# Attention and a product-key expert layer on one core: TensorE's head and tail work placed one or two units later, and matmuls whose results are not read

**Trace summary.** One profiled execution on the slowest core, in us unless ns is written; L12 is line 12 of the kernel. 1 busy time (PEld: TensorE's weight loads), 2 busy tenths in 40 slices (PEclk: granted clock), 3 DMA queues, 4 the chain that ended last, 5 costly groups with the idle time before them and its releaser, 6 DMA issues.

```text
span 3079.4 us, 104433 instructions
## 1 busy us (share of the span) xinstructions
PE 2648.7 (86%) x39235; PEld 1948.9 (63%) x39235; DVE 2733.0 (89%) x8176; ACT 1882.7 (61%) x3575; POOL 1893.4 (61%) x2194
## 2 busy tenths in 40 slices
PE   4677767777776564799999999999999999999999
PEld 1222332232232243688888888888888888888888
DVE  4989999899998956899999999999999999999996
ACT  5455555555545233667767767767776776676774
POOL 3999888999889901454555555455555555555554
PEclk8788888787787786899999999999999999999999
DMA  4233333333233230000000000000000000000000
GB/s 143 92 106 110 99 96 95 106 111 102 92 100 95 80 104 13 13 23 23 16 24 23 18 22 23 18 22 23 18 21 23 23 17 23 23 18 22 23 15 16
DMA packets 118569, 156.76 MB, mean 51 GB/s; under 512 B 15168, under 2 KB 82784, under 8 KB 117696
## 3 DMA queue, kind: packets, MB, share of 16 engines
q1 hardware_dynamic: 118208, 151.11, 15.5%
HBM read 104.94 MB, written 33.55 MB: 45 GB/s over the span
## 4 chain that ended last, share of the span: by engine, by line
PE 57%; DVE 2%; issue 1%; POOL 0%; DVEq 0%; ACT 0%; POOLq 0%
PE ps_h L1723 7%; PE ps_a L1737 7%; PE ps_o L1748 7%; PE ps_o L1749 7%; PE ps_o L1750 7%; PE ps_h L1725 7%; PE ps_h L1724 7%; PE ps_s L1702 5%; PE ps_s L1699 1%; DVE i L1804 0%; DVE stage L1875 0%; DVEq L1866 0%; PE ps_s L1711 0%; DVE uh L1862 0%; DVE vl L1865 0%
## 5 line engine op out<-in xcount | busy, mean ns | idle before, releaser
L1525 POOL TENSOR_TENSOR gp<-stage,gp 128x512 f16<-128x512 f32 x512 | 593.9, 1160 | 872.7 <-DVE uh L1862 507.5
L1723 PE MATMUL ps_h<-ext,down_t 128*128 128x128 f16 x4096 | 717.3, 220 | 14.4 <-ACT stage L1615 14.4
L1724 PE MATMUL ps_h<-ext,down_t 128*128 128x128 f16 x4096 | 715.9, 220 | 0.0
L1725 PE MATMUL ps_h<-ext,down_t 128*128 128x128 f16 x4096 | 715.8, 220 | 0.0
L391 POOL TENSOR_TENSOR prod<-state,q_s 128x512 f32<-128x512 f32 x512 | 642.1, 1268 | 91.5 <-DVE state L727 89.6
L1615 ACT ACTIVATE stage<-ps_h,scl 128x512 f32<-128x512 f32 x512 | 350.4, 685 | 468.3 <-PE ps_h L1725 461.8
L1748 PE MATMUL ps_o<-up_s,gp 128*128 128x256 f16 x2048 | 558.5, 273 | 5.2 <-POOL gp L1525 3.2
L1750 PE MATMUL ps_o<-up_s,gp 128*128 128x256 f16 x2048 | 558.6, 273 | 0.0
L1749 PE MATMUL ps_o<-up_s,gp 128*128 128x256 f16 x2048 | 558.5, 273 | 0.0
L1723 PEld LDWEIGHTS ps_h<-ext,down_t 128*128 128x128 f16 x4096 | 401.8, 98 | 49.3 <-ACT stage L1615 14.5
L1875 DVE SCALAR_TENSOR_TENSOR stage<-ps_a,scl,stage 128x512 f32<-128x512 f32 x512 | 381.2, 745 | 45.9 <-PE ps_a L1737 45.8
(11 more groups left out here) (230 smaller groups left out, 5359.3 us busy)
## 6 DMA issues: line engine op xcount, KB each, us to landing
v_d<-v_dram SPq DMA_DIRECT2D x192, 256.0 KB
v_s<-v_p SPq DMA_DIRECT2D x192, 64.0 KB, 2.0
x_in<-in_L_attn_x SPq DMA_DIRECT2D x16, 512.0 KB, 4.0
v_dram<-v_f SPq DMA_DIRECT2D x16, 512.0 KB, 3.1
x_res<-in_L_attn_x SPq DMA_DIRECT2D x16, 512.0 KB, 5.9
x2t_dram<-x2t SPq DMA_DIRECT2D x16, 512.0 KB, 3.0
x_dram<-x SPq DMA_DIRECT2D x16, 512.0 KB, 4.2
exs<-x2t_dram SPq DMA_DIRECT2D x64, 128.0 KB, 2.0
```

What stands on the lines that cost most here:

```text
L1525: nc.gpsimd.tensor_tensor(gp[i][:, 1, :, ts], gh[i][:, j], gp[i][:, 0, :, ts], ALU.subtract).then_inc(s_gl, 1)
L1723: nc.tensor.matmul(out_k, down_t[:, 0, c, l, :], xt[i][:, 0, c, :], start=c == 0, stop=False)
L1724: nc.tensor.matmul(out_k, down_t[:, 0, c, l, :], xt[i][:, 1, c, :], start=False, stop=False)
L1725: last = nc.tensor.matmul(out_k, down_t[:, 1, c, l, :], xt[i][:, 0, c, :], start=False, stop=c == EG - 1)
```

**Starting point.**

| what | value |
| --- | --- |
| measured time, median of three | 3087.67 us |
| the profiled execution's own time | 3081.25 us |
| span of its profile | 3079.4 us |
| TensorE busy, VectorE busy | 2648.7 us (86%), 2733.0 us (89%) |
| ScalarE busy, GpSimd busy | 1882.7 us (61%), 1893.4 us (61%) |
| idle time of VectorE ahead of `kv` (L712), of it waiting for `vb` | 102.5 us, 98.4 us |
| mean granted TensorE clock | 0.911 |

**Computes.**

```python
def attn(x):                       # x: layernormed (2, 4096, 256)
    q, k, v = silu(x @ Wq), silu(x @ Wk), x @ Wv
    f = sigmoid(x @ Wf1 @ Wf2)
    S = f[..., :, None] * S + k[..., :, None] * v[..., None, :]    # scan over the tokens, per head
    o = einsum('bhk,bhkv->bhv', q * D ** -0.5, S)
    og = o * sigmoid(x @ Wg1 @ Wg2)
    og = og * rsqrt(mean(og * og, axis=-1) + EPS)                  # per head
    return (og * norm_weight) @ Wo
x = x + attn(layernorm(x))
x = x + ffn(layernorm(x))
# ffn: q = batchnorm(x @ w_q); similarities to two sets of 64 keys; top 8 of each, top 8 of their sums;
#      h = softmax(scores) * gelu(x . down_embed[indices]); out = sum of h * up_embed[indices]
```

**Patch.** In the attention, the transposes of the next tile's head move from units 4 and 5 to 6 and 7, the mean squares from 6 and 7 to 7 and 8, the output projection from 13 to 16 to 14 to 17, the transposes of `x2` from 26 and 27 to 28 and 29. VectorE's `head_low`, `tail_x1` and `tail_low` and GpSimd's `tail_rstd` move along, by one or two units. ScalarE evacuates both query banks ahead of the statistics of `x1`. Outside the loop, TensorE gets matmuls whose results are not read: 6 and 5 in the attention's end, 7 and 9 in `fold`, 16 at the start of `experts`.

```diff
@@ -396,7 +396,7 @@
                         head_rstd(n + 1)
                     if head and u in (18, 19):
                         third_part(n + 1, u - 18)
-                    if tail and u == 20:
+                    if tail and u == 21:
                         tail_rstd(n - 1)
 
             head_rstd(0)
@@ -560,11 +560,11 @@
                     second_part(n + 1)
                     thin(n + 1, 1 - b)
                 forget(n, b, 1)
-                if tail:
-                    tail_stats(n - 1)
                 if head:
                     query(n + 1, 1 - b, 0)
                     query(n + 1, 1 - b, 1)
+                if tail:
+                    tail_stats(n - 1)
                 tail_sq(n, 0)
                 if head:
                     keys(n + 1, 1 - b, 0)
@@ -747,18 +747,18 @@
                         tail_gate(n - 1, 1 - b, 1)
                     if cov and u == 4:
                         tail_cacc(n - 2)
-                    if head and u in (5, 6):
-                        head_low(n + 1, 1 - b, u - 5)
+                    if head and u in (6, 7):
+                        head_low(n + 1, 1 - b, u - 6)
                     if head and u in (11, 13):
                         head_rest(n + 1, 1 - b, (u - 11) // 2)
                     if tail and u in (9, 10):
                         tail_ogn(n - 1, u - 9)
-                    if tail and u in (16, 17):
-                        tail_x1(n - 1, u - 16)
+                    if tail and u in (17, 18):
+                        tail_x1(n - 1, u - 17)
                     if u == 20:
                         tail_gate(n, b, 0)
-                    if tail and u in (28, 29):
-                        tail_low(n - 1, u - 28)
+                    if tail and u in (30, 31):
+                        tail_low(n - 1, u - 30)
                 save_carry(n, b, CARRIES - 1)
 
             def both(piece, *args):
@@ -913,15 +913,15 @@
                     if cov and u < 4:
                         tail_cov(n - 2, u // 2, u % 2)
                     if tail:
+                        if u in (7, 8):
+                            tail_ms(n - 1, u - 7)
+                        if 14 <= u < 14 + SUB:
+                            tail_wo(n - 1, u - 14)
+                        if u in (28, 29):
+                            tail_x2t(n - 1, u - 28)
+                    if head_next:
                         if u in (6, 7):
-                            tail_ms(n - 1, u - 6)
-                        if 13 <= u < 13 + SUB:
-                            tail_wo(n - 1, u - 13)
-                        if u in (26, 27):
-                            tail_x2t(n - 1, u - 26)
-                    if head_next:
-                        if u in (4, 5):
-                            head(n + 1, 1 - b, u - 4)
+                            head(n + 1, 1 - b, u - 6)
                         if 8 <= u < 12:
                             head(n + 1, 1 - b, 2 + (u - 8) // 2, ((u - 8) % 2,))
                         if u in (13, 15):
@@ -947,10 +947,16 @@
             for c in range(EG):
                 for half in range(2):
                     tail_cov(n - 1, c, half)
+            def keep_busy(count):
+                for _ in range(count):
+                    nc.tensor.matmul(vb[0][:], ident[:], w_o[:].rearrange("p c n -> p (c n)"), start=True, stop=True)
+
             for g in range(EG):
                 tail_ms(n, g)
+            keep_busy(6)
             for s in range(SUB):
                 tail_wo(n, s)
+            keep_busy(5)
             for c in range(EG):
                 tail_x2t(n, c)
             for c in range(EG):
@@ -1170,9 +1176,14 @@
                                             start=c == 0, stop=c == EG - 1)
                 take(last)
 
+            def keep_busy(count):
+                for _ in range(count):
+                    nc.tensor.matmul(turn[2][:], ident[:], fq[:, 0, 0:512], start=True, stop=True)
+
+            pe.wait_ge(s_dl, NDT)
+            keep_busy(7)
             pe.wait_ge(s_v, 4)
             pe.wait_ge(s_ev, step[0] - BY_ACT)
-            pe.wait_ge(s_dl, NDT)
             for half in range(2):
                 for i in range(8):
                     g = half * 8 + i
@@ -1190,6 +1201,7 @@
                     largest(1)
 
             largest(2)
+            keep_busy(9)
 
         @block.vector
         def _(dve):
@@ -1758,6 +1770,8 @@
             sims(2, 1, 0, 0, SIM_STEPS)
             hidden(0, 0, 0, 2)
             hidden(0, 0, 0, 3)
+            for _ in range(16):
+                nc.tensor.matmul(ps_o[:], ones_c[:], m_c[:, 0:512], start=True, stop=True)
             turn(0, 6)
             pe.wait_ge(s_rtf, 1)
             sims(3, 1, 1, 0, SIM_STEPS)
```

**After the run.** Run time went up by 1.1%.

The changed kernel takes 3121.11 us, the median of four runs, against 3086.89 us before on the same chip. The ratio is 1.0109, with a 95% interval of 1.0092 to 1.0127: slower by 1.1%.

What follows compares the result with a forecast made beforehand. VectorE was taken to bound the attention. Net about 1.2 us a pass times 15 passes gave 18 us; plus 4, less 2 outside the loop, 20 us gained: 3068 us, range 3048 to 3095 us.

Steps and rivals of the forecast that it cites:

- three stalls of VectorE (0.81, 1.50 and 1.33 us) would go: Attention pass: VectorE's stalls behind TensorE's waits for the next tile's transposes and the query evacuation mostly go, about 3.6 us gained.
- the projection behind `head_low` makes a new stall of 1.1 us: Unit 7: first projection directly follows head_low while VectorE at once wants the vb behind it, about 1.1 us lost a pass.
- the covariance behind the late `tail_low` costs 1.3 us: Pass's end: first covariance starts about 2.4 us later against roughly one microsecond of VectorE's work, about 1.3 us lost.
- the strongest way to lose: Low TensorE clock makes both new stalls near 2.5 us, 5 against 3.6 us a pass; about 3105 us; slower: 0.16.
- the filled waits outside the loop are worth 4 us less 2: Outside the attention loop: unread matmuls keep the clock up, 4 us gained; they could run past the waits, 2 us lost.

**Why the prediction was wrong.**

I had forecast 3068 us, faster, with 0.16 for slower. Measured were 3121.11 us, 1.1% slower.

**Main cause.** At the end of each pass of the attention TensorE's granted clock is 0.58 instead of 0.87, and the matmuls that VectorE's last and first products of a pass stand behind take twice their time (3.78 us instead of 1.98 for the same four). A pass grew from 64.73 to 68.60 us, 54 us over 14 passes; the expert loop gave 15.6 us back. One source of the low clock is that the change moves TensorE's waits to the place right ahead of the pass's end. With the queries ahead of the statistics and nothing else changed, the clock was 0.72, the kernel took 3120 us and a pass 67.23 us. With TensorE's two waits in it filled by unread matmuls the clock was 0.88, a pass took 64.95 us and the kernel 3077.9 us; 29.6 us of that gain lie in the attention, 13.4 us in the expert loop. With the whole change but the transposes of `x2` and VectorE's `tail_low` at their old units, the same filling took a pass from 68.08 to 65.04 us. The Trainium skill, page "TensorE: Matmul & The Clock Gate", section "HAM oscillation — how this bites in real kernels", describes waits that recur with every tile and set the clock back each time. The trace agrees: the clock was 0.5 when TensorE went on after the waits of 3.94 and 3.77 us of the reordered kernel, and 0.62 on average over the 16 us around its pass's end.

The waits are not all of it. The gates' projections at the pass's end (L842, 16 of 128 rows) are work during or behind which the clock falls in every kernel where it had not fallen already. These stretches show it, before, with the whole change, and with all the moves but not the reorder (first the stretch, its length and TensorE's busy time; the granted clock is third from the end, 0.50 for 1.2 GHz and 1.00 for 2.4 GHz):

```profile
742.00:751.00 9.00, 7.93 (x35) 3.18 (x39) 9.00 (x13) 5.89 (x10) 9.00 (x9) 1.00 0.33 96
751.10:754.40 3.30, 3.30 (x13) 1.38 (x6) 3.30 (x4) 0.00 (x0) 3.30 (x4) 0.50 0.45 163
```

```profile
704.50:711.20 6.70, 3.10 (x19) 1.05 (x17) 4.90 (x7) 3.50 (x9) 6.70 (x7) 1.00 0.47 114
711.30:724.80 13.50, 13.45 (x28) 4.54 (x27) 10.33 (x13) 5.36 (x8) 13.18 (x11) 0.50 0.27 85
```

```profile
702.80:709.50 6.70, 6.69 (x34) 2.39 (x30) 5.95 (x8) 4.17 (x8) 5.57 (x6) 1.00 0.42 116
709.60:719.70 10.10, 8.96 (x19) 3.13 (x19) 8.52 (x12) 3.72 (x6) 10.10 (x9) 0.50 0.21 71
```

Before, the clock falls behind these matmuls and is back 3.4 us later (in eleven of twelve passes). It does the same in the reordered and filled kernel, though TensorE had not waited over 0.5 us for 22 us. There the filling did two things: it took away the stretch at the low clock ahead of the pass's end, and the fall came 5.2 to 5.5 us after the first of these matmuls instead of 2.4 to 3.2, behind them and no longer among them. With the whole change the clock falls ahead of them, and then stays low for 13.7 to 20.5 us though TensorE is busy throughout. With the moves alone it falls between the first four and the last four, 11 us after TensorE's last wait over 0.5 us. With the whole change, filling was not enough: the clock rose only to 0.69. So for the reorder the waits are shown as the cause, and for the late transposes of `x2` the way to the low clock is read from the traces and not shown. That the few rows make the clock fall is a reading too; no run changed those matmuls.

**Step: three stalls of VectorE (0.81, 1.50 and 1.33 us) would go, 3.6 us a pass.** This is the step that failed, for the two larger ones. They were read off as VectorE's loss, but GpSimd has no gap in that stretch: it takes 24.1 us from its first `v_p` to the product of the pass's last unit with them and, in the kernel with the reorder alone, without them. VectorE then waits for `kv_p`, GpSimd's product, instead (3.8 us before, 29.6 us after in all). Held at the clock of before by the filling, the reorder was worth nothing: a pass took 64.95 us against 64.73.

**Step: the projection behind `head_low` makes a new stall of 1.1 us.** Right: 1.22 us. With the head's transposes, `head_low` and the mean squares at their old units the kernel took 3114.5 us and a pass was 0.4 us shorter, so this is a side matter.

**Step: the covariance behind the late `tail_low` costs 1.3 us.** There is a stall of 2.07 us behind it, but 1.12 us of that kind stand there with the reorder alone, the covariance in its old place, so its own share stays open. Units 28 to 31 took 13.12 us instead of 8.42, 4.7 us more. Two things were left out of the sum: the clock, and that the transposes of `x2` now stand among the gates' matmuls ahead of the `vb` of unit 30 (a stall of 1.69 us). I had named the low clock as the strongest way to lose, and gave it 3105 us and a small chance. What I did not do was ask where the wait would be, once it was moved, and what follows it. The pure cost of the late covariance at full clock was not measured: the filling of the changed kernel, 15 and 10 matmuls, did not hold the clock (3112.2 us).

**Step: the filled waits outside the loop are worth 4 us less 2.** The sum was too small and the reason mostly wrong. The unread matmuls alone made the kernel 0.64% faster (3067.1 us). By the profiles, 15.6 us apart, nothing of it comes from the attention's end and `fold`, 1.8 us from the first two periods of the expert loop, and nearly all the rest because the loop no longer lost 0.46 us at every second period. With matmuls of four columns in their place those periods were as short. What seems to matter is how many instructions the program has there, not what they do; only the first two periods depended on the work.

**Adding up.** The parts are not additive. The reorder alone costs 2.5 us a pass, the moves alone (with unread matmuls of four columns, 3115.6 us) 3.3, both 3.9. Each alone brings the clock of the pass's end down, to 0.72 and 0.68; both together, to 0.58. The moves alone also made TensorE's wait for the queries longer, 7.54 us instead of 5.51.

**What to carry to other kernels.**

Before removing a stall of the bounding engine, see whether another engine works through the same stretch without a gap; if so, removing the stall brings nothing, and a wait for that engine takes its place. When a wait of TensorE moves, ask what comes behind its new place: at the low clock it should meet work with slack, not the matmuls that others wait for, and work that brings the clock back, which the matmuls of 16 rows here did not. Read a change by stage, and check the period of every loop that it does not touch: here an untouched loop moved by -15.6 us and, in one experiment, by +57 us against the kernel before, more than the change itself.

**What the runs showed of the hardware.**

- The granted clock does not follow the busy share alone. With filling matmuls it was 0.99 in a stretch of 10 us in which TensorE was busy for 5.5 us, and after 3.77 us of idle time 0.61 over the next 16 us, though TensorE was busy for 15.7 us of those. In nine of the eleven kernels it fell 2.4 to 5.7 us after the first of a pass's eight matmuls of 16 rows, with no wait over 0.5 us for 5.9 to 22 us before; in the other two it fell ahead of them and stayed low through them.
- A loop of TensorE with some 28 iterations of two periods lost between 0 and 3.9 us at an iteration, with the same instructions in it. Every steady period was 28.35 us in six kernels with the diff's unread matmuls; without them every second one was 28.81 us on average before and 28.93 us with the reorder alone, and 28.47 us with the reorder and 17 or 43 filling matmuls; in one kernel with those matmuls and 43 more in the attention loop it was 30.65 us.
- By their times these are waits for instructions. In the last of these kernels all 26 of TensorE's waits of 1.2 to 2.5 us ended 1.6 to 1.8 us after a packet of 16384 bytes had landed on the queue marked `instruction`; in the kernel before, 16 waits of 0.3 to 0.7 us ended 1.3 to 1.6 us after one. Why the packets come late in one layout of the program and not in another was not found.
